# Routing and expert weights of a two-layer transformer with experts, in one block instead of two

### What is the reference?

```python
# layer 0 experts: weights are normalised, w = v / max(|v|, eps) * g
gates = softmax(xf @ _wn(gate_v, gate_g).T + gate_b)
_, top_idx = top_k(gates, 2)
for i in range(E):                       # E = 8, D = 256, H = 1024
    mask = any(top_idx == i, axis=1)
    W1 = _wn(w1_v[i], w1_g[i])           # norm along D
    h = silu(xm @ W1.T + b1[i])
    W2 = _wn(w2_v[i], w2_g[i])           # norm along H
    out = out + mask * (h @ W2.T + b2[i])
x = x + gb * out
# layer 1 experts: H = 512, no normalised weights, gelu,
# and the two outputs are mixed by the softmax weights of the two experts
```

### What was edited?

Three things. `moe_route` and `moe_weights` become one block, `moe_prepare`. In it GpSimd subtracts the low parts of all first matrices and of the first four second matrices, VectorE those of the last four, after its routing program; the second matrices get two staging buffers as the first ones had; ScalarE writes the root of each expert to a row of its own, and VectorE inverts them after the routing; the one-hot rows of the placement go through a ring of eight slots instead of 64 buffers; the scratch lies in the activations' buffer, which has been stored by then. And the gate rows of `z_d` are written in `out_project`, from a copy in SBUF, on SyncE's queue, instead of in attention, from DRAM, on GpSimd's.

```diff
 # attention
-                        if s < B:
-                            if s:
-                                pool.wait_ge(pv_done, NV * (s - 1) + 1)
-                            pool.dma_start(self.z_d[layer][s * L:(s + 1) * L, D:2 * D], self.mod_d[layer, 1, s, :].partition_broadcast(L)).then_inc(self.gates_in, 16)
                         pool_step(pool, s % SETS, s, STEPS - 1 - s)
-                    pool.wait_ge(self.gates_in, 16 * B * (layer + 1))
 # out_project, SyncE
+                    sp.dma_start(later[:, :, :].rearrange("p b d -> p (b d)"), self.mod_d[layer, 1, :, :].rearrange("b d -> (b d)").partition_broadcast(P)).then_inc(later_in, 16)
+                    sp.wait_ge(later_in, 16)
+                    for b in range(B):
+                        sp.dma_start(self.z_d[layer][b * L:(b + 1) * L, D:2 * D].rearrange("(t p) d -> p t d", p=P),
+                                     later[:, b, :].unsqueeze(1).broadcast_to([P, TPB, D])).then_inc(gate_rows, 16)
+                    sp.wait_ge(gate_rows, 16 * B)
 # moe
                 self.moe_input(layer)
-                self.moe_route(layer)
...
-                self.moe_weights(layer)
+                self.moe_prepare(layer)
 # moe_prepare
+            OH = 8
+            st2 = [quarter(2 + i, NH * D).rearrange("p (c n) -> p c n", c=NH) for i in range(2)]
+            ON_POOL = EXPERTS // 2
+            def after_lo2(eng, e):
+                if e < ON_POOL:
+                    eng.wait_ge(lo2, e + 1)
+                else:
+                    eng.wait_ge(lo2_late, e - ON_POOL + 1)
 # SyncE
+                    for e in range(2, EXPERTS):
+                        sp.wait_ge(lo1, e - 1)
+                        load1(e)
+                        after_lo2(sp, e - 2)
+                        load2(e)
 # GpSimd
+                    for e in range(EXPERTS):
+                        pool.wait_ge(hi1, e + 1)
+                        nc.gpsimd.tensor_tensor(self.w1[:, e, :, 1, :], st1[e % 2], self.w1[:, e, :, 0, :], ALU.subtract).then_inc(lo1, 1)
+                        if e < ON_POOL:
+                            pool.wait_ge(hi2, e + 1)
+                            nc.gpsimd.tensor_tensor(self.w2[:, e, :, 1, :], st2[e % 2], self.w2[:, e, :, 0, :], ALU.subtract).then_inc(lo2, 1)
 # ScalarE (the squares only in layer 0)
+                    for e in range(EXPERTS):
+                        act.wait_ge(w1_in[e % 2], 16 * (e // 2) + 16)
+                        for i in range(2 if normed else 0):
+                            if e > 0:
+                                act.wait_ge(ss2, 2 * e - 1 + i)
+                            nc.scalar.activation(sq[i], ...Square).then_inc(sq1, 1)
+                        nc.scalar.activation(self.w1[:, e, :, 0, :], st1[e % 2], ACT.Copy).then_inc(hi1, 1)
+                        act.wait_ge(w2_in[e % 2], 16 * (e // 2) + 16)
+                        for i in range(2 if normed else 0):
+                            act.wait_ge(ss1, 2 * e + i + 1)
+                            nc.scalar.activation(sq[i], ...Square).then_inc(sq2, 1)
+                        nc.scalar.activation(self.w2[:, e, :, 0, :], st2[e % 2], ACT.Copy).then_inc(hi2, 1)
+                        if normed:
+                            act.wait_ge(ss2, 2 * e + 2)
+                            nc.scalar.activation(rt[:, e, :], pbc[:, e % 2, 0:D], ACT.Sqrt).then_inc(root, 1)
 # TensorE
+                    def places(i0, i1):
+                        for i in range(i0, i1):
+                            pe.wait_ge(oh_ready, i + 1)
+                            nc.tensor.matmul(pi[:, 0:UNITS_X], oh_row[:, i % OH, :], oh_unit[:, i % OH, :], start=(i == 0), stop=(i == 2 * TILES - 1)).then_inc(oh_used, 1)
+                    if normed:
+                        norms(0)
...
+                    if normed:
+                        norms(1)
+                        for e in range(2, 6):
+                            norms(e)
+                            places((e - 2) * TILES // 2, (e - 1) * TILES // 2)
+                        norms(6)
+                        norms(7)
+                    else:
+                        places(0, 2 * TILES)
 # VectorE: the routing program as before, but
+                        if i >= OH:
+                            dve.wait_ge(oh_used, i - OH + 1)
 # and behind it
+                    for e in range(EXPERTS):
+                        if e >= ON_POOL:
+                            dve.wait_ge(hi2, e + 1)
+                            tt(self.w2[:, e, :, 1, :], st2[e % 2], self.w2[:, e, :, 0, :], ALU.subtract).then_inc(lo2_late, 1)
+                        if normed:
+                            dve.wait_ge(root, e + 1)
+                            ts(rt[:, e, :], rt[:, e, :], 1e-12, None, ALU.max).then_inc(rt_ch, 1)
+                            dve.wait_ge(rt_ch, 2 * e + 1)
+                            nc.vector.reciprocal(rt[:, e, :], rt[:, e, :]).then_inc(rt_ch, 1)
+                            dve.wait_ge(rt_ch, 2 * e + 2)
+                            tt(self.s2[:, e, :], self.s2[:, e, :], rt[:, e, :], ALU.mult).then_inc(s2_ready, 1)
```

More of the change, by code:

```diff
@@ L135, in resident @@
         keep = lambda n: ctx.enter_context(nc.semaphore(n))
-        self.gates_in = keep("gates_in")
         self.fetched = [keep(f"fetched{i}") for i in range(RING)]
@@ L1653, in _, with moe_prepare @@
                     run(dve, slot)
-    def moe_route(self, layer):
-        nc, d, T = self.nc, self.dram, self.T
+    def moe_prepare(self, layer):
+        nc, d, T, H, NH = self.nc, self.dram, self.T, self.H, self.NH
         TE = TILES * EXPERTS
+        normed = layer == 0
+        w1_src = d["L0_w1T"] if normed else d["L1_ffn_W1"]
+        w2_src = d["L0_w2T"] if normed else d["L1_ffn_W2"]
         with ExitStack() as ctx:
@@ L1661, in moe_route, with words @@
             sem = lambda n: self.sem(ctx, T + n)
+            free, taken = self.zh[:, :, :, :].rearrange("p t w d -> p (t w d)").bitcast(F32), 0
+            def words(n):
+                nonlocal taken
+                taken += n
+                return free[:, taken - n:taken]
+            by_te = lambda: words(TE).rearrange("p (t e) -> p t e", e=EXPERTS)
+            by_et = lambda: words(TE).rearrange("p (e t) -> p e t", e=EXPERTS)
             iota = sb("iota", [P, 64])
             low = sb("low", [P, P])
-            ones = sb("rones", [P, TE])
-            te = {n: sb("te_" + n, [P, TILES, EXPERTS]) for n in ("eq", "oh1", "oh2", "mask")}
-            et = {n: sb("et_" + n, [P, EXPERTS, TILES]) for n in ("cnt", "sum", "slot")}
-            best = sb("best", [P, 2, TILES])
-            at = sb("at", [P, TILES])
-            i99 = sb("i99", [P, EXPERTS])
-            e8 = {n: sb("e8_" + n, [P, EXPERTS]) for n in ("prev", "n", "incl", "base")}
-            M = N_TOK // ROWS
-            work = sb("work", [P, max(TE, XT * (EXPERTS - 1))])
+            fl = sb("fl", [P, 2, TILES])
+            hi = sb("hi", [P, 2, TILES])
+            code = sb("code", [P, TILES])
+            M = N_TOK // ROWS
+            thr = sb("thr", [P, M])
+            ones = words(TE)
+            te = {n: by_te() for n in ("eq", "oh1", "oh2", "mask")}
+            et = {n: by_et() for n in ("cnt", "sum", "slot")}
+            best = words(2 * TILES).rearrange("p (k t) -> p k t", k=2)
+            at = words(TILES)
+            i99 = words(EXPERTS)
+            e8 = {n: words(EXPERTS) for n in ("prev", "n", "incl", "base")}
+            work = words(max(TE, XT * (EXPERTS - 1)))
             te["tmp"] = work[:, 0:TE].rearrange("p (t e) -> p t e", e=EXPERTS)
@@ L1686, in moe_route @@
-            wd = sb("wd", [P, TILES, EXPERTS]) if layer == 1 else None
-            pi = self.ps(ctx, T + "pi", [P, 512])
-            row_in, oh_ready, inv_done, wd_ready, w_out = (sem(n) for n in ("row_in", "oh_ready", "inv_done", "wd_ready", "w_out"))
-            oj = et["cnt"][:, :, :].rearrange("p e t -> p (e t)")[:, 0:XT]
+            oj = et["cnt"].rearrange("p e t -> p (e t)")[:, 0:XT]
+            iota_h = words(P // 2).bitcast(F16)
+            spare = words(UNITS_X)
+            inv = words(3 * UNITS_X).rearrange("p (a u) -> p a u", a=3)
@@ new lines, in moe_prepare @@
+            OH = 8
+            oh_row = words(OH * P // 2).bitcast(F16).rearrange("p (i n) -> p i n", n=P)
+            oh_unit = words(OH * UNITS_X // 2).bitcast(F16).rearrange("p (i n) -> p i n", n=UNITS_X)
+            wd = by_te() if layer == 1 else None
+            QT = TILES // 4
+            assert DC * H <= QT * D and NH * D <= QT * D
+            quarter = lambda i, n: self.x[:, i * QT:(i + 1) * QT, :].rearrange("p t d -> p (t d)")[:, 0:n]
+            st1 = [quarter(i, DC * H).rearrange("p (c n) -> p c n", c=DC) for i in range(2)]
@@ L1690, in moe_route @@
+            st2 = [quarter(2 + i, NH * D).rearrange("p (c n) -> p c n", c=NH) for i in range(2)]
+            HS = DC * H // 2
+            if normed:
+                sq = [words(HS) for i in range(2)]
```

(114 more changed lines are left out.)

195 lines of the change are left out of this document (27 added, 168 removed).

### What did one profiled run look like?

One profiled execution on the slowest core, in us unless ns is written; L12 is line 12 of the kernel. 1 busy time (PEld: TensorE's weight loads), 2 busy tenths in 40 slices (PEclk: granted clock), 3 DMA queues, 4 the chain that ended last, 5 costly groups with the idle time before them and its releaser, 6 DMA issues. The chain is left out here.

```text
span 2509.9 us, 50742 instructions
## 1 busy us (share of the span) xinstructions
PE 1938.6 (77%) x15132; PEld 1258.1 (50%) x15133; DVE 1597.4 (64%) x3416; ACT 1109.5 (44%) x2280; POOL 898.4 (36%) x991
## 2 busy tenths in 40 slices
PE   5994578875486999999779689999997433259894
PEld 2772233454275899999645222333332333047773
DVE  3653355557644677667568578878881787546763
ACT  2651345635064444444245166666675342123331
POOL 1442556812001344444336212211211032048884
PEclk8995778985566999999989689999997755579997
DMA  4336543204153233333244535111100022346665
GB/s 145 114 110 147 79 85 89 58 16 129 54 184 120 56 75 74 72 67 75 49 156 149 149 48 77 44 45 44 51 16 15 30 67 72 107 119 122 123 120 122
DMA packets 177016, 218.06 MB, mean 87 GB/s; under 512 B 28900, under 2 KB 137732, under 8 KB 176292
## 3 DMA queue, kind: packets, MB, share of 16 engines
q1 hardware_dynamic: 139428, 145.97, 18.2%
q0 software_dynamic: 37120, 70.07, 16.7%
q10 hardware_dynamic: 320, 0.16, 0.0%
HBM read 144.41 MB, written 83.79 MB: 91 GB/s over the span
## 5 line engine op out<-in xcount | busy, mean ns | idle before, releaser
L901 DVE TENSOR_REDUCE a_mx<-a_pmx 128x1 f32<-128x512 f32 (+2 forms) x960 | 495.3, 574 | 227.6 <-PE a_pmx L834 173.9
L989 ACT ACTIVATE a_probs<-a_pst 128x512 f32<-128x512 f32 (+3 forms) x928 | 420.8, 524 | 282.8 <-PE a_pst L849 282.2
L1937 PE MATMUL m_ph<-m_zh,m_w 128*128 128x256 f16 x2808 | 322.2, 274 | 23.9 <-DVE m_zh L2025 23.8
L1951 PE MATMUL m_py<-m_w,m_zh 128*128 x2808 | 319.4, 273 | 1.5 <-DVE x_res L2018 1.1
L1937 PEld LDWEIGHTS m_ph<-m_zh,m_w 128*128 x2808 | 272.8, 98 | 65.8 <-issue 32.7
L935 POOL TENSOR_SCALAR_AFFINE_SELECT a_probs<-a_probs 128x512 f32<-128x512 f32 x256 | 163.1, 637 | 383.2 <-ACT a_probs L989 382.1
L1892 POOL DMA_INDIRECT x_res<-z_d,m_src x156 | 154.8, 993 | 404.6 <-issue 210.9
L849 PE MATMUL a_pst<-a_Qs,a_Ks 50*128 50x192 f16 (+5 forms) x1344 | 214.0, 303 | 100.9 <-DMA a_Qs<-a_nmp 71.6
L1951 PEld LDWEIGHTS m_py<-m_w,m_zh 128*128 128x128 f16 x2808 | 269.2, 98 | 34.9 <-issue 2.7
L1907 POOL DMA_INDIRECT x_d<-x_res,m_dst x156 | 254.2, 1630 | 80.2 <-issue 49.0
L861 PE MATMUL a_pacc<-a_probs,a_V 128*32 128x128 f32 (+5 forms) x2688 | 249.2, 444 | 6.2 <-POOL a_probs L937 3.7
(11 more groups left out here) (223 smaller groups left out, 2989.3 us busy)
## 6 DMA issues: line engine op xcount, KB each, us to landing
v_d<-p_vt SPq DMA_DIRECT2D x16, 1024.0 KB, 4.6
parts_d<-p_part SPq DMA_DIRECT2D x64, 256.0 KB, 2.6
a_V<-v_d SPq DMA_DIRECT2D x32, 512.0 KB, 3.9
a_Qs<-parts_d SPq DMA_DIRECT2D x192, 64.0 KB, 2.2
a_Ks<-parts_d SPq DMA_DIRECT2D x192, 64.0 KB, 2.2
z_d<-mod_d POOLq DMA_DIRECT2D x8, 1024.0 KB, 17.3
x_d<-x_res SPq DMA_DIRECT2D x8, 1024.0 KB, 5.0
z_d<-m_zh SPq DMA_DIRECT2D x16, 512.0 KB, 3.2
```

Source lines behind the costliest of these rows:

```text
L901: nc.vector.tensor_reduce(mx[:, par % 2, part, hs[0]:hs[0] + len(hs), i], src, AX.X, ALU.max, negate=True).then_inc(m_done, 1)
L989: nc.scalar.activation(probs[:, (hg * NV + v) % NPB, h:h + per, q0:q1], src, ACT.Exp, scale=HD ** -0.5 / QK_SCALE ** 2).then_inc(exp_done, 1)
L1937: mm = nc.tensor.matmul(ph[:, (G * par + g) % 4, q * ROWS:(q + 1) * ROWS], self.w1[:, bass.ds(e, 1), c, wp, m * P:(m + 1) * P].rearrange(" ...
L1951: mm = nc.tensor.matmul(py[:, a, 0:D], hh[:, par, m, hp, a * P:(a + 1) * P], self.w2[:, bass.ds(e, 1), m, wp, :].rearrange("p a n -> p (a ...
```

### How long did it take before?

| what | value |
|---|---|
| median of three runs | 2506.2 us (2504.03 to 2511.78) |
| the profiled execution | 2511.84 us, span 2509.9 us |
| TensorE / VectorE / ScalarE / GpSimd busy | 77 / 64 / 44 / 36 % |
| block of routing, layer 0 | 638 to 683.2 us of the span |
| block of weights, layer 0 | 683.85 to 802.4 us |
| block of routing, layer 1 | 2108 to 2157.9 us |
| block of weights, layer 1 | 2158.42 to 2212.87 us |

### What was expected?

Full overlap of routing with weights could take away at most 48 + 50 = 98 us; not all was expected. 2506 less 28 (layer 0), 22 (layer 1) and 2 (gate rows) gave 2454 us, range 2432 to 2480.

### What happened to the run time?

New time over old: 0.9644, so faster.

The changed kernel takes 2418.43 us (median of four runs, 2413.68 to 2422.02) against 2505.11 us (2503.3 to 2511.78). The ratio is 0.9644, with a 95% interval of 0.9627 to 0.966: 3.6% faster, or 87 us. The forecast was 2454 us with a range of 2432 to 2480, so the kernel is faster by more than the range allowed.

A forecast was written before the change was run, and what follows sets the result against it.

The forecast's parts named there:

- The step that failed: Attention stage: no wait of note hangs on the gate rows, so taking them away saves 2 us at best.
- Overlap in layer 0: Merged routing and weights block, layer 0: 48 us of routing hidden, about 20 given back, saves 28 us.
- the round trip of squares, sums and root: Layer 0 weights phase: ScalarE and TensorE alternate for each expert, TensorE busy 91.47 of 116 us; the new code keeps this.
- such late loads: Layer 1 block: the last two experts' second matrices load only after VectorE leaves the routing, a tail of 10 us.
- Overlap in layer 1: Merged block, layer 1: routing 50 us, about 20 of blocking, tail of 10; 80 instead of 102, saves 22 us.
- the blocking of VectorE by GpSimd: Layer 1 block: GpSimd's low-part subtractions collide with VectorE and add about 20 us to 50 us of routing.
- the tail of late loads: End of layer 1's block: the last two experts' second matrices wait for VectorE to leave the routing, 10 us.
- The output projection: Output projection: 4 MB written from SBUF, 5.0 us per MB, so 20 us, hidden behind a stage of about 45.
- the rival that would have made the kernel slower: Gate rows keep 17.3 us per megabyte, one after another; each output projection held about 30 us, kernel near 2516; slower 0.03.

### Why was the prediction wrong?

**What set the outcome.** The kernel became 87 us faster, and more than half of that has nothing to do with the routing. Before, four DMA copies in each attention stage each wrote a megabyte of gate rows out of DRAM by reading one 1 KB row 1024 times. While such a copy ran, the DMA engines were 81% busy for 17 us and moved 100 GB/s, and six loads of the attention on another queue took 11 to 13 us to issue instead of 3.3. The small stores of the row maxima, for which TensorE waits, were slow beside the copies or were issued late behind these loads. In the first attention stage TensorE waited 64.1 us for them, and 19.7 us in the changed kernel: 44 of the 50 us by which this stage got shorter. With these copies alone moved to the output projection and taken from SBUF, the kernel before went from 2514.8 to 2460.6 us. Left in their place and on their queue, but reading SBUF, it took 2462.8 us; reading 1024 different rows of DRAM, 2464.0 us, with 5.7 us for a megabyte instead of 17. So the cause is the source, one short row read over and over; the place and the queue matter little. The different rows lay in another tensor; that the first tensor alone is not slow is seen from a load that reads 4 KB of it 128 times, and lands in 5.6 us for 512 KB.

**The step that failed.** The prediction said that no wait of note hung on the gate rows in the attention stage, and gave 2 us for taking them away. It measured 54 us. It is true that no engine waited for the copies themselves; the harm went through other transfers that ran beside them. The row that should have raised the question was in hand: 17.3 us for a megabyte, beside 5.0 us for another megabyte. It was used only for the opposite fear, that the copies would stay slow in their new place. And the page before had 71.6 us of TensorE's idle time put down to the stores of the row maxima, 4 KB each, 64.1 us of them in the first attention stage. Not all of that was the copies' doing, as 19.7 us stayed in that stage without them, but among the attention's large transfers the copy stood out by its median time to landing, 17.3 us beside 3.9 us for the loads of 512 KB.

**Overlap in layer 0: 28 us forecast, 18 measured.** The reasoning held that the round trip of squares, sums and root stays as long as it was and that about 20 of the 48 us would be given back. Given back were 30 us, so this term was sized 10 us too small. Before, the rounds from one expert to the next took 12.6 to 14.0 us. In the changed kernel four of seven took 10.3 to 13.9 us, one 17.0, and two were far longer. One took 21.9 us, in which TensorE waits for VectorE's first one-hot rows; without GpSimd's subtractions it took 15.5 us. The other took 32.5 us, with a hole of 23.7 us in ScalarE, because the load of a second matrix waited for VectorE to leave the routing. The forecast named such late loads for layer 1 only. But the hole was not simply additive: with all subtractions moved to GpSimd, so that no load waits for VectorE, the round with the hole fell to 14.9 us and the block got only 3.6 us shorter. Two rounds grew by 3 us each at a lower granted clock of TensorE (0.60 between 647 and 698 us, against 0.77 between 656 and 686 us), and the end of the block grew by 7 us, as VectorE came later and was held by the subtractions. Without any subtraction on GpSimd the block fell to 128.6 us, 12.6 above the 116 us that the weights alone had taken.

**Overlap in layer 1: 22 us forecast, 26 measured.** 80 us were forecast for the block and 78.7 measured, and both terms came out: the blocking of VectorE by GpSimd was taken as about 20 us, and the 189 instructions of the routing took 61.85 us instead of 44.33, 17.5 more; the tail of late loads was taken as 10 us and took 11.2. With all subtractions on GpSimd the tail went and the same instructions took 71.83 us, so the block stayed at 77.7 us; with none on GpSimd they took 44.34 us and the block 55.3.

**The output projection.** It was to stay at about 45 us with 4 MB more to write, as a store from SBUF is fast. It took 46.0 and 49.1 us, where it had been 46.1 and 46.8. This held but for 2 us in layer 1, and the rival that would have made the kernel slower, 17 us for each megabyte there as well, did not come: the source was SBUF, the four stores went out together, and a megabyte landed in 8.2 us. (Four copies of 17.3 us are 69 us, 24 more than a stage of 45; the forecast put this rival at about 30.)

**The sum.** The two merged blocks give 18 + 26 = 44 us, and 44 us were measured with the block alone (2514.8 to 2470.6 us), against 50 forecast. The miss of 36 us below the forecast is the 54 us of the gate rows against the 2 forecast, less the 6 us that the blocks fell short; that leaves 10 us the other way, as much as the kernel before itself differs between the runs that these numbers come from (2505 and 2515 us). So the misses have opposite signs, and part of the large one is hidden in the total by the 10 us that layer 0 gave less than forecast.

### What carries over to other kernels?

Compare the landing times of transfers of equal size before judging a DMA harmless. That no engine waits for a copy does not make it free: the one that took three times as long as another of the same bytes kept the DMA engines 81% busy for 17 us, and loads and small stores of two other queues went out late beside it. Here it was a broadcast out of DRAM that repeated one row of 1 KB; reading the row into SBUF once and writing from there took the megabyte from 17 to 5.3 us. And work moved to GpSimd to run beside VectorE was not free of VectorE: a scan over 8 elements took 3.83 us instead of 0.17 beside a GpSimd subtraction of 4.07 us, and an addition of 32 elements 1.95 us beside one of 2.13 us. The stall is recorded as busy time and no wait is shown for it, so look for instructions of one form with two durations.

### What was not expected?

- One megabyte from DRAM to DRAM took 17.3 us with one source row of 1 KB read 1024 times, and 5.7 us with 1024 different rows. While it ran, DMA engines 81% busy moved 100 GB/s; with different rows 73% and 214 GB/s.
- VectorE's busy time contains its stalls: the same 189 instructions showed 71.83 us beside GpSimd's subtractions and 44.34 us without.
- The same copies hurt layer 0's attention far more than layer 1's. In the four kernels without them that were compared (the changed one; and the kernel before with the copies moved, read from SBUF, or read from different rows) the first attention stage was 41 to 50 us shorter, and the stretch with layer 1's attention only 4 to 14. In layer 1 TensorE was busy 12.24 of 20 us beside the first copy (1440 to 1460 us) and 19.0 of 20 beside each of the other three, and it waited 7.4 us for the row maxima in all. Whether that is due to the longer steps of the full causal attention was not tried.
